# Four convolution layers in two stages: TensorE's program written out step by step, zeros multiplied at the stage starts, and first loads reordered

## The edit

TensorE's steps in both convolution stages go through `written_out`, which has no loop; the other engines keep theirs. A counter that TensorE raised before each convolution (`begun`) is dropped. `start_from_zero` multiplies zeros into a PSUM tile at the start of each stage and around its first and last units, and the convolution behind it adds to that tile (`begin`) instead of overwriting it. At the start, the weights of the first convolution are loaded apart from the rest, the seam rows of the first unit come from the input and not from another tile, and the zeros and table load are moved. The tile `left` of the second stage now shares storage with `raw` and its first four units are loaded during the fit.

```diff
+def written_out(step, n_steps):
+
+    for s in range(n_steps):
+        step(s, s, lambda d, r, s=s: (s + d) // r)
...
+def start_from_zero(pe, zeros, ps, rounds):
+
+    for n in range(rounds):
+        for a in range(2):
+            for c in range(4):
+                pe.matmul(ps[32 * c:32 * c + 32, a, :], zeros[64 * a:64 * a + 64, 0, 0:PAIR],
+                          zeros[64 * a:64 * a + 64, 0, :], start=n == 0, stop=False)
...
-def conv(pe, begun, weights, ks, ps, first, second):
-
-
-    pe.sem_inc(begun, 1)
+def conv(pe, weights, ks, ps, first, second, begin=True):
...
-                                 start=kw == 0, stop=kw == 2)
+                                 start=begin and kw == 0, stop=kw == 2)
...
+            sp.dma_start(weights[:, 0:1, :, :, :], weights_d[:, 0:1, :, :, :]).then_inc(first_weights_in, 16)
+            load_halves(sp, 0, (1,))
+            sp.dma_start(weights[:, 1:N_CONV, :, :, :], weights_d[:, 1:N_CONV, :, :, :]).then_inc(params_in, 16)
...
-            pool.memset(zeros[:, :, :], 0.0).then_inc(ready, 1)
+            pool.memset(x_seam[:, :, :, OFF - 1:OFF + W + 1:W + 1], 0.0).then_inc(ready, 1)
+            for u in range(2):
+                for v in range(2):
+                    pool.dma_start(x_seam[64 * u:64 * u + 32, 0, v, MIDDLE], pair_rows(x, 0, u, v, 0)) \
+                        .then_inc(x_seamed[0], 16)
...
+            pe.wait_ge(zeros_ready, 1)
+            start_from_zero(pe, zeros, ps[0], 4)
             pe.wait_ge(ready, N_READY)
+            pe.wait_ge(first_weights_in, 16)
+            pe.wait_ge(x_in[0], 128)
 
             def step(s, at, quot):
+                if at == 1:
+                    start_from_zero(pe, zeros, ps[3], 3)
...
                     if j < n_units - 1:
-                        pe.wait_ge(h_seamed[1], 2 * n + 4)
                         if j >= 1:
                             pe.wait_ge(o_ready, n)
...
+                        if j >= n_units - 3:
+                            start_from_zero(pe, zeros, ps[3], 3)
+                        pe.wait_ge(h_seamed[1], 2 * n + 4)
...
+                        if j == 0:
+                            start_from_zero(pe, zeros, ps[1], 3)
+                            pe.wait_ge(params_in, 48)
...
-            steps(pe, step)
+            written_out(step, n_steps)
...
+            sp.wait_ge(d_ready, NCH)
+            for n in range(LEFT_AHEAD):
+                sp.dma_start(left[:, n, :, MIDDLE], x2[n:n + 1, :, :, :]).then_inc(left_in, 16)
...
         def _(pe):
+            start_from_zero(pe, zeros, ps[0][0], 6)
             pe.wait_ge(ready, N_READY)
...
-            steps(pe, step)
+            written_out(step, n_steps)
...
             dve.wait_ge(ready, N_READY)
+            dve.wait_ge(left_in, 16 * LEFT_AHEAD)
```

More of the change, by code:

```diff
@@ L37 @@
 N_CONV = 6
+LEFT_AHEAD = 4
 def run_steps(eng, step, groups, n_steps, unroll):
@@ L133, in build_phase_a @@
         ps = [ctx.enter_context(nc.psum_tensor(f"ps{k}", [128, 2, W], F32)) for k in range(4)]
+        first_weights_in = sem("first_weights_in")
         params_in = sem("params_in")
+        params_ready = sem("params_ready")
+        zeros_ready = sem("zeros_ready")
         links_in = sem("links_in")
@@ L139, in build_phase_a @@
         x_seamed = [sem(f"x_seamed{r}") for r in range(XR)]
-        begun = sem("begun")
         pool_begun = sem("pool_begun")
@@ L159, in build_phase_a @@
         block = ctx.enter_context(nc.Block())
-        N_READY = 15
+        N_READY = 12
         def steps(eng, step):
@@ L175, in _ @@
         def _(sp):
-            sp.dma_start(weights[:, 0:N_CONV, :, :, :], weights_d[:, 0:N_CONV, :, :, :]).then_inc(params_in, 16)
-            sp.dma_start(bias[:, 0:N_CONV], bias_d).then_inc(params_in, 16)
-            sp.dma_start(mask[:, :], mask_d).then_inc(params_in, 16)
             def load(n, at):
@@ L186, in load @@
                     sp.wait_ge(y_ready, n - XR + 1)
+                if at == n_units - 1:
+                    sp.wait_ge(zeros_ready, 1)
                 for u in range(2):
@@ L204, in store_difference @@
                     sp.dma_start(dd[bass.ds(n, 1), :, :], dw[0:QUAD, at % XR, 0, :]).then_inc(d_stored[at % XR], 16)
-            for n in range(3):
-                load_halves(sp, n, (1,))
+            sp.dma_start(weights[:, 0:1, :, :, :], weights_d[:, 0:1, :, :, :]).then_inc(first_weights_in, 16)
+            load_halves(sp, 0, (1,))
+            sp.dma_start(weights[:, 1:N_CONV, :, :, :], weights_d[:, 1:N_CONV, :, :, :]).then_inc(params_in, 16)
+            load_halves(sp, 1, (1,))
+            load_halves(sp, 2, (0, 1))
             sp.dma_start(weights[:, N_CONV:2 * N_CONV, :, :, :], weights_d[:, N_CONV:2 * N_CONV, :, :, :]) \
@@ L233, in _ @@
                 pool.memset(t[:, :, :, OFF - 1:OFF + W + 1:W + 1], 0.0).then_inc(ready, 1)
-            pool.memset(x_seam[:, :, :, OFF - 1:OFF + W + 1:W + 1], 0.0).then_inc(ready, 1)
             pool.memset(ident[:, :], 0.0).then_inc(ident_ready, 1)
             pool.memset(ones[:, :], 1.0).then_inc(ident_ready, 1)
-            pool.wait_ge(ready, N_READY)
             def difference(n, at, rounds):
@@ L259, in input_seam @@
                 for p in range(2):
-                    if at + p < n_units:
+                    if 0 < at + p < n_units:
                         for q in (32 * p, 64 + 32 * p):
@@ L263, in input_seam @@
                                          x_rows[q:q + 32, at % XR, :, MIDDLE]).then_inc(x_seamed[(at + p) % XR], 16)
-            for q in (32, 96):
-                pool.dma_start(x_seam[q:q + 32, 0, :, MIDDLE], zeros[q:q + 32, :, :]).then_inc(x_seamed[0], 16)
             for n in range(2):
                 input_seam(n, n, 1)
+            pool.wait_ge(ready, N_READY)
             pool.wait_ge(ident_ready, 2)
@@ L292, in step @@
                         pe.wait_ge(h_ready[0], 2 * s)
-                    conv(pe, begun, weights, entries(0, at, n_units), ps[0], x_seam[:, slot, :, :], x_rows[:, slot, :, :]) \
+                    conv(pe, weights, entries(0, at, n_units), ps[0], x_seam[:, slot, :, :], x_rows[:, slot, :, :],
+                         at > 0) \
                         .then_inc(conv_done[0], 1)
@@ L297, in step @@
                     if j < n_units - 1:
-                        pe.wait_ge(h_seamed[1], 2 * n + 4)
                         if j >= 1:
                             pe.wait_ge(o_ready, n)
-                        conv(pe, begun, weights, entries(3, j, n_units), ps[3], h_rows[1][:, j % 2, :, :],
-                             h_seam[1][:, (j + 1) % 2, :, :]).then_inc(conv_done[3], 1)
+                        if j >= n_units - 3:
+                            start_from_zero(pe, zeros, ps[3], 3)
+                        pe.wait_ge(h_seamed[1], 2 * n + 4)
+                        conv(pe, weights, entries(3, j, n_units), ps[3], h_rows[1][:, j % 2, :, :],
+                             h_seam[1][:, (j + 1) % 2, :, :], 0 < j < n_units - 3).then_inc(conv_done[3], 1)
                 if at >= 2 and at - 2 < n_units:
@@ L307, in step @@
                         pe.wait_ge(h_ready[1], 2 * n)
-                    conv(pe, begun, weights, entries(2, j, n_units), ps[2], y_seam[:, j % 2, :, :],
+                    conv(pe, weights, entries(2, j, n_units), ps[2], y_seam[:, j % 2, :, :],
                          y_rows[:, j % XR, :, :]).then_inc(conv_done[2], 1)
@@ L315, in step @@
                             pe.wait_ge(y_ready, n)
-                        conv(pe, begun, weights, entries(1, j, n_units), ps[1], h_rows[0][:, j % 2, :, :],
-                             h_seam[0][:, (j + 1) % 2, :, :]).then_inc(conv_done[1], 1)
-            steps(pe, step)
+                        conv(pe, weights, entries(1, j, n_units), ps[1], h_rows[0][:, j % 2, :, :],
+                             h_seam[0][:, (j + 1) % 2, :, :], j > 0).then_inc(conv_done[1], 1)
+            written_out(step, n_steps)
             pe.wait_ge(h_ready[0], 2 * n_units)
@@ L325, in _ @@
         def _(act):
-            for n in range(3):
-                load_halves(act, n, (0,))
+            load_halves(act, 0, (0,))
+            act.dma_start(bias[:, 0:N_CONV], bias_d).then_inc(params_in, 16)
+            act.dma_start(mask[:, :], mask_d).then_inc(params_in, 16)
+            load_halves(act, 1, (0,))
+            act.wait_ge(zeros_ready, 1)
+            nc.scalar.activation(bias[:, N_CONV:N_CONV + 1], zeros[:, 0, 0:1], ACT.Relu).then_inc(table_loaded, 1)
             act.wait_ge(ready, N_READY)
-            nc.scalar.activation(bias[:, N_CONV:N_CONV + 1], bias[:, 0:1], ACT.Relu).then_inc(table_loaded, 1)
+            act.wait_ge(params_ready, 4)
             def relu(k, n, at):
@@ L366, in _ @@
             v = nc.vector
+            v.memset(zeros[:, :, :], 0.0).then_inc(zeros_ready, 1)
+            for u in range(2):
+                v.memset(x_seam[64 * u + 32:64 * u + 64, 0, :, MIDDLE], 0.0).then_inc(ready, 1)
             for t in (x_rows, y_rows, *h_rows):
```

(35 more changed lines are left out.)

## The computation

```python
def conv_layer(x, w1, b1, w2, b2):          # layers 0, 1 and 3
    out = relu(conv3x3(x, w1) + b1)
    return conv3x3(out, w2) + b2 + x
...
def layer2(x):
    x_left = pad(x[..., :W - 1], one zero at the left)
    xc = x - x_left
    In_max = abs(xc).max()
    x1 = part_quant1(xc, In_max, 8)
    ...                                     # fit of blocks of the first image
    return rr + x_left
```

## The kernel as it stood

| | |
|---|---|
| median of 3 runs | 4359.36 us (4358.73 to 4359.55) |
| profiled execution, its own time | 4359.16 us |
| its span | 4357.5 us |
| TensorE matmul busy | 4196.7 us (96%) |
| VectorE busy | 3593.4 us (82%) |
| ScalarE busy | 2333.7 us (54%) |
| GpSimd busy | 2513.5 us (58%) |
| mean granted TensorE clock | 0.985 |
| instruction queue (q8) | 90 packets, 1.47 MB |

### Its profile

The page is one execution under the profiler, slowest core; times in us unless marked ns, Lnnn a source line. Parts: engine busy times, 40 slices in busy tenths (PEclk is TensorE's granted clock), DMA queues, the critical chain, the costliest instruction groups (busy, mean ns, idle before and its releaser), DMA issues. The chain is left out here.

```text
span 4357.5 us, 183160 instructions
## 1 busy us (share of the span) xinstructions
PE 4196.7 (96%) x74322; PEld 2234.6 (51%) x74322; DVE 3593.4 (82%) x4249; ACT 2333.7 (54%) x2128; POOL 2513.5 (58%) x3373
## 2 busy tenths in 40 slices
PE   8999999999999999999999997775999999999998
PEld 3455666778874334555555674332533333333333
DVE  5777777777777777777777776997999999999998
ACT  4555555555545555555555554554666666666665
POOL 3444444344434444444444441783988999998998
PEclk9999999999999999999999998897999999999999
DMA  5555555555555655555555553456777777777776
GB/s 148 168 162 168 164 166 165 165 167 163 169 159 168 169 153 152 154 150 155 152 152 153 152 154 92 97 116 173 253 252 252 255 252 252 253 252 251 254 250 199
DMA packets 439670, 792.88 MB, mean 182 GB/s; under 512 B 102912, under 2 KB 135680, under 8 KB 439552
## 3 DMA queue, kind: packets, MB, share of 16 engines
q1 hardware_dynamic: 323168, 520.18, 39.0%
q0 software_dynamic: 114624, 268.63, 21.8%
q10 hardware_dynamic: 1760, 2.36, 0.2%
HBM read 353.51 MB, written 301.99 MB: 150 GB/s over the span
## 5 line engine op out<-in xcount | busy, mean ns | idle before, releaser
L101 PE MATMUL ps<-h_rows,weights 64*32 64x512 f32 x12288 | 1548.2, 590 | 8.9 <-DVE h_seam L378 8.6
L101 PE MATMUL ps<-h_seam,weights 64*32 64x512 f32 x12288 | 1439.7, 590 | 0.0
L914 POOL DMA_DIRECT2D out<-ow_b x2040 | 1212.0, 601 | 138.2 <-issue 77.0
L249 POOL TENSOR_TENSOR dw<-ow 128x1024 f32<-128x1024 f32 x256 | 483.5, 1889 | 1246.7 <-DVE ow L394 1246.7
L378 DVE COPY h_seam<-h_rows 32x1024 f32<-32x1024 f32 x1028 | 702.4, 683 | 595.2 <-ACT h_rows L342 579.0
L342 ACT ACTIVATE h_rows<-ps,bias_t 128x1024 f32<-128x1024 f32 x510 | 568.1, 1114 | 824.0 <-PE ps L101 799.8
L101 PEld LDWEIGHTS ps<-h_rows,weights 64*32 64x32 f32 x12288 | 575.9, 106 | 537.3 <-issue 425.3
L262 POOL DMA_DIRECT2D x_seam<-x_rows x1026 | 618.0, 608 | 331.5 <-DMA x_rows<-x_in 308.5
L101 PE MATMUL ps<-x_seam,weights 64*32 64x512 f32 x6168 | 778.8, 592 | 19.0 <-DMA x_seam<-x_rows 14.0
L101 PE MATMUL ps<-y_seam,weights 64*32 64x512 f32 x6168 | 774.7, 589 | 0.9 <-DVE y_seam L378 0.9
L101 PE MATMUL ps_b<-x_seam_b,weights 64*32 64x512 f32 x6168 | 724.4, 590 | 25.3 <-DVE x_seam_b L1054 24.0
(11 more groups left out here) (115 smaller groups left out, 5752.0 us busy)
## 6 DMA issues: line engine op xcount, KB each, us to landing
x_seam<-x_rows POOLq DMA_DIRECT2D x1026, 128.0 KB, 2.8
layer_rows<-ow SPq DMA_DIRECT2D x256, 512.0 KB, 3.2
left<-layer_rows SPq DMA_DIRECT2D x256, 512.0 KB, 4.1
out<-ow_b POOLq DMA_DIRECT2D x2040, 64.0 KB, 2.9
x_rows<-x_in SPq DMA_DIRECT2D x2036, 64.0 KB, 2.3
fit<-layer_rows SPq DMA_DIRECT2D x504, 128.0 KB, 3.9
layer_differences<-dw SPq DMA_DIRECT2D x128, 128.0 KB, 2.9
raw<-layer_differences SPq DMA_DIRECT2D x64, 256.0 KB, 5.9
```

Source lines behind the costliest of these rows:

```text
L101: last = pe.matmul(ps[32 * c:32 * c + 32, a, :], weights[64 * a:64 * a + 64, ks[p], p, kw, :], src[64 * a:64 * a + 64, e, OFF - 1 + kw:OFF ...
L249: pool.tensor_tensor(dw[:, slot, :, :], ow[:, slot, :, MIDDLE], ow[:, slot, :, OFF - 1:OFF + W - 1], ALU.subtract).then_inc(d_ready, 1)
L914: eng.dma_start(pair_rows(out, g, u, v, m + p), ow[q:q + 32, slot, v, :]).then_inc(done, 16)
```

## A guess before measuring

TensorE was taken to set the first stage's pace, with VectorE nearly full in the second. Savings of 11 + 9 + 6 + 2 + 3 + 3 = 34 us gave 4325 us, range 4303 to 4342 us.

## Timing with the edit

The edit hardly moved the run time (-0.35%).

The changed kernel takes 4343.41 us (median of 6 runs, 4341.89 to 4346.17); the kernel before takes 4358.83 us beside it (6 runs, 4358.40 to 4359.55). The ratio is 0.9965, with a 95% interval of 0.9955 to 0.9976: 15.4 us less, and 18 us more than forecast. The profiled execution took 4346.17 us with a span of 4344.4 us, the slowest of its six, so the two traces differ by 13.1 us of span.

What follows compares the result with a forecast made beforehand.

Steps and rivals of the forecast that it cites:

- Loop exits of the first stage: First convolution stage: leaving a loop costs 4.5 us, twice; without loops about 9 us less, and 2 more for entries.
- The start: Kernel start: direct row fetch, split weights and warm-up bring the first matmul from 13.98 to about 6.5 us, saving 8 to 10.
- Between the stages: Before the second stage's first convolution: other operand loaded ahead and a warm-up, 6 us less.
- The drain: End of the first stage: zeros there give perhaps 2 us.
- The second stage and the dropped counter: Second stage: 3 us for loop exits; dropped counter per convolution: some 3 us over both stages.
- The other side: Second stage: TensorE's instructions run dry beside transfers, 4.5 us some thirty times, about 4460 us; slower by over 0.2%: 0.08.

## Afterwards

### Why the prediction was wrong

The direction and the places were right, the sum was not: 34 us were forecast, to 4325 us, and 15.4 us were measured, to 4343.41 us. The main cause of the measured outcome is that the change touches only the edges of the stages. Of the 13.1 us between the two traces 2.8 are won at the start, 4.5 at one loop exit, 2.2 in the second half of the first stage with its drain, 1.5 in the fit (no run shows why), 1.8 at the start of the second stage and 0.4 in the rest of it. The steady steps are what they were: 10.30 us in the first stage in a loop and written out alike, and about 5.2 us in the second, because VectorE sets that pace. With VectorE's copies there cut short, the same written-out program ran the second stage 14.1 us faster, at 5.15 us to a step.

- **Loop exits of the first stage, forecast 11 us, measured 4.5.** The step that failed: one stall of 4.5 us was seen at one exit, and the forecast said that "that happens twice in this stage" and added 2 us for loop entries. The trace of before has the other exit too, and it costs nothing there (steps of 10.31 us). The slow step at the second loop's entry (11.09 us) is still 11.02 us without any loop on TensorE, and gone (10.30 us) with the writing out alone, so its cause is open. Writing out alone measured 2.9 us, with an interval from 7 us faster to 1 us slower. Which exit stalls depends on the program: in the kernel before the long step stood at the same exit in two traces (14.79 and 14.88 us), with 160 instructions put ahead it was at the other exit (12.65 us), and with the changed kernel's loops put back the first stage had none and the last exit of the second stage had one (7.54 us for a step of 5.2). The ReLU that the forecast calls the first of a step is the second; the spacing that it read is the same.
- **What the stall is made of.** TensorE stood still for 2.53 us in the middle of a convolution, and waited for code: the first packet of its instruction queue in 1169 us began at 1288.05 us, 0.2 us after it had run dry, and its next matmul came 2.33 us later. Five more stalls at loop exits, in four traces, ended 2.4 to 2.6 us after such a packet began. Then TensorE ran at a granted clock of 0.50 from about 1291.6 to 1295 us, which cost nearly 2 us more. In the Trainium skill, "TensorE: Matmul & The Clock Gate" (The HAM clock gate) says that the array's clock is halved unless the array has been busy; the trace agrees, at 0.50 after this pause and after the 5.72 us at the start.
- **The start, forecast 8 to 10 us, measured 2.8.** The forecast went by the first matmul alone. It did come 5.45 us earlier, at 8.53 us (forecast 6.5). But the second step needs the second unit's rows, the DMA engines were full, and its convolution waited until 19.58 us and ran at half clock. Loading those rows ahead of the first loop's other weights moved it to 19.21 us only, so that order was not the bound. Two rivals were not tried: the sum of the early bytes, and 576 KB of weights that first serve at step 128. These were issued at 12.97 us, beside the copies that TensorE waited for (from 12.71 us on, 5.9 us to land); in the trace with the loops put back the first copies went out ahead of them, landed in 3.0 us, and the wait was 2.46 us. Multiplying zeros through the wait gave the clock back (2.6 us for the convolution instead of 5.1), so part of what was lost here was the clock; how much of that reaches the end is not settled.
- **Between the stages, forecast 6 us, measured 1.8.** The step misread a row: "the first convolution starts at 3017.30" was the time at which the chain passed to TensorE. The first convolution had begun at 3008.52 us, 7.7 us into its stage. After the change its operand is ready 6.0 us into the stage, 1.6 us sooner than before, but the convolution begins at 7.6 us, behind 7.73 us of zeros. What was won is the full clock in it.
- **The drain, forecast 2 us: right.** From the last ReLU to the last sum it took 7.39 us before and 5.60 after, 1.8 us won.
- **The second stage and the dropped counter, forecast 6 us, measured 0.4.** The steps of the first stage did not shorten without the counter (10.30 us in both). In the second stage the kernel before lost about 1.5 us at a loop exit and took it back at 5.15 us to a step, until VectorE set the pace again.
- **The other side: instructions, fetched once each, running dry some thirty times, 4460 us.** It did not happen, although the instruction queue moved 9.65 MB instead of 1.47. The one sign of it is a pause of 0.47 us at 1422.08 us, 2.6 us after a packet that came 10.6 us behind the last one, with the DMA engines full. In the Trainium skill, "Runtime: NRT & Kernel Launch" (Instruction fetch mechanics) says that code is fetched ahead in straight order and that a taken branch to code that isn't held must wait for a fetch. The steady 10.30 us agree with the first part. For the second, the branches back to a loop's start show no packet at all and cost nothing; the wait came on leaving a loop, at six exits of sixteen.

### What to carry to other kernels

A bubble seen once at a loop's edge is one event: before multiplying it by the number of loops, look at the other edges in the same trace and at the instruction queue's packets there, and before writing out a loop for it, note that it may go or come with any shift of the program. At the start of a pipeline, follow the second and the third step's operands as well as the first's, and what else is loaded beside them, for an earlier first matmul wins nothing if the next ones wait for transfers and the clock drops in between. Where zeros are multiplied to keep the clock up, compare their end with the time at which the operand is ready (7.6 and 6.0 us into the second stage here). Where two engines run at nearly the same pace (5.15 and 5.2 us to a step here), savings on the faster one are worth nothing until the slower one is lightened.

### What the runs showed of the hardware

- Some 37,000 matmul instructions, each fetched once, kept the array at the pace of a loop that needs no fetch (10.30 us to a step), and at 5.15 us in the second stage, beside 256 GB/s of transfers, once VectorE's copies were cut short. The longest pause was 0.47 us.
- A loop that ran for 1169 us fetched no code in that time; the next packet of instructions came on leaving it. At six loop exits of sixteen TensorE ran out of work meanwhile, stood still for 1.05 to 2.69 us, and went on 2.3 to 2.6 us after the packet started. After the pauses of 2.53 and 2.69 us the granted clock was 0.50, after those of 1.05 to 1.34 us it stayed at 1.00.
- A counter raise costs nothing in the steady steps (10.30 us with and without four of them in a step), but 160 of them in a row moved the first matmul from 13.98 to 30.99 us. From the end of the last initial sum on VectorE, at 6.4 us in that trace, that is an estimate of 0.15 us each.
